# The last batch's output product as token rows, with z added by TensorE, and an order of its own for the last pair of heads

## What was changed

- `output` for the last batch becomes `output_rows`: the pair's attention result is the stationary operand and Wo the moving one, in two products of 128x128 for each pair instead of one of 128x256. The result has positions on the partitions, so that the turn `YT'` of the tail is left out and `finish` reads this bank.
- VectorE's `add_z` of the tail is left out; `rows_of_z` adds z + bo into the same bank by two products with the identity, ahead of all others.
- TensorE's tail has another order: z, pairs 0 to 4, turn of pair 7, attend 6, pair 5, attend 7, pairs 6 and 7. Attend 7 writes into `qk_ps`, which is unused by then, and VectorE, not ScalarE, copies it out.
- In pair 7 of the last step, ScalarE normalises before it does the copies `turned` of pair 6 and `attended` of pair 5. VectorE takes the reciprocals of the two heads apart (`sums0`, `sums1`), the first before the pieces of `b`, the second behind `turned`; GpSimd starts on the first alone.

```diff
@@ -84,10 +84,10 @@
 
 
 FILL = {('pro0', 'xT'): 6, ('pro0', 'mixin'): 7, ('pro0', 'vr2'): 4, ('pro1', 'red'): 13, ('pro1', 'mixin'): 6, ('pro0', 'mix1'): 3, ('pro1', 'xT'): 10, ('pro1', 'scan0'): 6, ('pro0', 'vr3'): 7, ('pro1', 'dec1'): 2, ('pro0', 'takex'): 2, ('pro1', 'xhat2'): 5, ('pro1', 'hrstd'): 7, ('pro0', 'scan3'): 3, ('pro0', 'scan2'): 2, ('pro1', 'vr1'): 1, ('pro1', 'kkrr'): 3, ('pro1', 'mix1'): 2, ('pro0', 'ln1'): 1, ('pro0', 'scan0'): 2, ('pro1', 'vr2'): 3, ('pro0', 'mix0'): 2, ('pro1', 'vr0'): 1}
-SLOTS = {'pe': ['scores', 'a', 'project', 'turn', 'b', 'attend', 'c'], 'act': ['exp0', 'qk', 'exp1', 'a', 'turned', 'b', 'c', 'attended', 'norm'], 'dve': ['max0', 'max1', 'a', 'qk', 'b', 'sums', 'turned', 'c'], 'pool': ['b', 'a', 'norm', 'c'], 'pe0': ['attend6', 'turn', 'project', 'start', 'attend7'], 'act0': ['turned', 'attend6', 'qk', 'start', 'attend7'], 'dve0': ['turned', 'start', 'qk']}
+SLOTS = {'pe': ['scores', 'a', 'project', 'turn', 'b', 'attend', 'c'], 'act': ['exp0', 'qk', 'exp1', 'a', 'turned', 'b', 'c', 'attended', 'norm'], 'dve': ['max0', 'max1', 'a', 'qk', 'b', 'sums', 'turned', 'c'], 'pool': ['b', 'a', 'norm', 'c'], 'pe0': ['attend6', 'turn', 'project', 'start', 'attend7'], 'act0': ['turned', 'attend6', 'qk', 'start', 'attend7'], 'dve0': ['turned', 'start', 'qk'], 'dve_end': ['max0', 'max1', 'a', 'sums0', 'b', 'turned', 'sums1', 'c'], 'act_end': ['exp0', 'exp1', 'a', 'b', 'norm', 'turned', 'attended', 'c']}
 SECTIONS = {
     "pro0": BEFORE["pro0"], "pro1": BEFORE["pro1"], "first": FIRST_ORDER, "loop": ORDER, "pre": ORDER, "last": ORDER,
-    "tail": LATE,
+    "tail": ["Y'", "yst'", "yn'", "OT'"],
 }
 POOL_HEADS = [0]
 ACT_HEADS = [1]
@@ -266,6 +266,7 @@
         pv_s = sem("pv_s")
         rden_s = sem("rden_s")
         attn_s = sem("attn_s")
+        last_pv_s, last_attn_s = sem("last_pv_s"), sem("last_attn_s")
         y_s = sem("y_s")
         stats3, mean3, eps3, rstd3_s, yn_s = (sem(n) for n in ("stats3", "mean3", "eps3", "rstd3_s", "yn_s"))
 
@@ -639,7 +640,8 @@
 
             def normalise(b, p):
 
-                act.wait_ge(rden_s, NP * b + (p + 1))
+                ending = isinstance(b, int) and NP * b + p == NP * B - 1
+                act.wait_ge(rden_s, NP * b + (p + 1) + (1 if ending else 0))
                 for h in ACT_HEADS:
                     for it in range(ET):
                         last = act.activation(prob[:, p % 2, h, it, :], prob[:, p % 2, h, it, :], ACT.Copy,
@@ -695,7 +697,8 @@
                         for name in stages(section, 0, w):
                             stage(section, b, name)
                 for p in range(NP):
-                    for w in SLOTS["act"]:
+                    ending = section == "last" and p == NP - 1
+                    for w in (SLOTS["act_end"] if ending else SLOTS["act"]):
                         if w == "exp0":
                             exps(b, p, 0)
                         if w == "exp1":
@@ -722,9 +725,8 @@
                 stage("pro1", -1, name)
 
             def tail():
+                turned(B - 1, NP - 1)
                 attended("tail", B - 1, NP - 2)
-                turned(B - 1, NP - 1)
-                attended("tail", B - 1, NP - 1)
 
             run_steps(act, step, tail)
 
@@ -948,6 +950,11 @@
                 dve.wait_ge(turn_s, 16 * b + (2 * p + 2))
                 dve.tensor_copy(probT[:, p % 2, 1, :, :], t_ps[1][:, :, :]).then_inc(probT_s[1], 1)
 
+            def last_sums(h):
+                dve.wait_ge(prob_s, 16 * (B - 1) + 2 * NP - 1 + h)
+                par = (NP - 1) % 2
+                dve.reciprocal(rden[:, par, h, :], prob_sum[:, par, h, :]).then_inc(rden_s, 1)
+
             def sums(b, p):
                 dve.wait_ge(prob_s, 16 * b + (2 * p + 2))
                 dve.reciprocal(rden[:, p % 2, :, :], prob_sum[:, p % 2, :, :]).then_inc(rden_s, 1)
@@ -957,15 +964,13 @@
                 ps, free = scratch(section, b, "Y'")
                 dve.wait_ge(zres_s, b)
                 dve.tensor_tensor(y_sb[:, :], ps[:, 0:E], zres[:, :], ALU.add).then_inc(free, 1)
-                if section == "tail":
-                    return
                 dve.wait_ge(free, use(section, "Y'", b)[2] + 1)
 
                 dve.tensor_copy(carrier[:, 1:2], carrier[:, 0:1]).then_inc(y_s, 1)
 
             def finish(section, b):
 
-                bank, ready, before = use(section, "YT'", b)
+                bank, ready, before = use(section, "Y'" if section == "tail" else "YT'", b)
                 if section == "tail":
                     dve.wait_ge(scr_ready, ready)
                     rows = scr[bank][:, 0:E].rearrange("p (t n) -> p t n", t=ET)
@@ -984,7 +989,7 @@
                 dve.wait_ge(rstd3_s, b)
                 rows = yn
                 if section == "tail":
-                    rows = scr[use(section, "YT'", b)[0]][:, 0:E].rearrange("p (t n) -> p t n", t=ET)
+                    rows = scr[use(section, "Y'", b)[0]][:, 0:E].rearrange("p (t n) -> p t n", t=ET)
                 for t in range(ET):
                     last = dve.tensor_scalar(yn[:, t, :], rows[:, t, :], mv3[:, t, 0:1], rstd3[:, t:t + 1],
                                              ALU.subtract, ALU.mult)
@@ -1053,7 +1058,10 @@
                     if w == "qk":
                         qk_out(b, 0)
                 for p in range(NP):
-                    for w in SLOTS["dve"]:
+                    ending = section == "last" and p == NP - 1
+                    for w in (SLOTS["dve_end"] if ending else SLOTS["dve"]):
+                        if w in ("sums0", "sums1"):
+                            last_sums(int(w[4]))
                         if w == "max0":
                             maxes(b, p, 0)
                         if w == "max1":
@@ -1073,7 +1081,8 @@
 
             def tail():
                 turned(B - 1, NP - 1)
-                add_z("tail", B)
+                dve.wait_ge(last_pv_s, 1)
+                dve.tensor_copy(attnT[:, NP - 1, :], qk_ps[:, 0, :]).then_inc(last_attn_s, 1)
                 finish("tail", B)
                 finish_normed("tail", B)
                 store_out("tail", B)
@@ -1377,14 +1386,44 @@
                     read(section, b, f"V{p // 4}0")
                     read(section, b, f"V{p // 4}1")
 
+            def output_rows(pairs):
+
+                ps = scr[use("tail", "Y'", B)[0]]
+                for p in pairs:
+                    if p == NP - 1:
+                        pe.wait_ge(last_attn_s, 1)
+                    else:
+                        pe.wait_ge(attn_s, NP * (B - 1) + p + 1)
+                    for t in range(ET):
+                        last = pe.matmul(ps[:, t * P:(t + 1) * P], attnT[:, p, t * P:(t + 1) * P], wo1_sb[:, p, :],
+                                         start=False, stop=(p == NP - 1 and t == ET - 1))
+                return last
+
+            def rows_of_z():
+
+                pe.wait_ge(zres_s, B)
+                ps = scratch("tail", B, "Y'")
+                for t in range(ET):
+                    pe.matmul(ps[:, t * P:(t + 1) * P], zres[:, t * P:(t + 1) * P], ident[:, :], start=(t == 0), stop=False)
+
+            def attend_last():
+
+                for h in range(2):
+                    pe.wait_ge(probT_s[h], NP * B)
+                for jt in range(ET):
+                    for h in range(2):
+                        last = pe.matmul(qk_ps[h * DH:(h + 1) * DH, 0, :], v1_sb[:, jt, NP - 1, h * DH:(h + 1) * DH],
+                                         probT[:, (NP - 1) % 2, h, jt, :], start=(jt == 0), stop=(jt == ET - 1))
+                last.then_inc(last_pv_s, 1)
+
             def tail():
+                rows_of_z()
+                output_rows(range(NP - 3))
+                turn_probs(False, B - 1, NP - 1)
                 attend(False, B - 1, NP - 2)
-                turn_probs(False, B - 1, NP - 1)
-                output("tail", B, range(NP - 2))
-                attend(False, B - 1, NP - 1)
-                output("tail", B, range(NP - 2, NP))
-                read("tail", B, "Y'")
-                turn(scratch("tail", B, "YT'"), y_sb).then_inc(scr_ready, 1)
+                output_rows([NP - 3])
+                attend_last()
+                output_rows([NP - 2, NP - 1]).then_inc(scr_ready, 1)
                 output_turned("tail", B)
 
             pe.wait_ge(setup, START_STEPS)
```

## The program it belongs to

```python
# z: (8, 128, 256) = (batch, d_model, position)
q, k, v = jnp.split(w_heads, 3, axis=1)              # 16 heads of 64, 256 positions
score = jnp.einsum('bndi,bndj->bnij', rq, k) * SCALE
prob = jax.nn.softmax(score, axis=-1)
attn_vec = jnp.einsum('bnij,bndj->bndi', prob, v).reshape(bsz, N_HEAD * D_HEAD, qlen)
attn_out = jnp.einsum('od,bdl->bol', Wo, attn_vec) + bo[None, :, None]
x = attn_out + z
m = jnp.mean(x, axis=1, keepdims=True)
var = jnp.var(x, axis=1, keepdims=True)
out = (x - m) * jax.lax.rsqrt(var + LN_EPS)          # norm over the 128 rows of d_model
```

## The kernel as it stood

| | |
|---|---|
| time, median of 3 runs | 558.25 us (558.08 to 559.24) |
| profiled execution, its own time | 558.1 us |
| its span in the trace | 556.4 us |
| PE busy | 541.4 us (97%) |
| DVE busy | 374.0 us (67%) |
| ACT busy | 357.9 us (64%) |
| POOL busy | 206.6 us (37%) |
| chain that ended last | PE 89%, DVE 4%, POOL 2%, ACT 2% |
| granted clock of PE, mean | 0.998 |

### Profiler output for the unedited kernel

One profiled execution on the slowest core, in us unless ns is written; L12 is line 12 of the kernel. 1 busy time (PEld: TensorE's weight loads), 2 busy tenths in 40 slices (PEclk: granted clock), 3 DMA queues, 4 the chain that ended last, 5 costly groups with the idle time before them and its releaser, 6 DMA issues.

```text
span 556.4 us, 12413 instructions
## 1 busy us (share of the span) xinstructions
PE 541.4 (97%) x4324; PEld 432.4 (78%) x4324; DVE 374.0 (67%) x902; ACT 357.9 (64%) x1091; POOL 206.6 (37%) x238
## 2 busy tenths in 40 slices
PE   8989999999999999999999999999999999999995
PEld 7979777877977788878878778787887777777673
DVE  3766886876688766867668665876778667544652
ACT  1334467765878378764888458764787567856781
POOL 3423382436335252445424263435325152201311
PEclk9999999999999999999999999999999999999999
DMA  6750000000000000000000100000000000000000
GB/s 217 272 240 11 2 1 1 1 21 2 1 1 13 17 0 0 0 28 0 0 0 0 28 0 0 0 28 0 0 0 0 20 1 2 2 11 0 1 11 10
DMA packets 6076, 13.10 MB, mean 24 GB/s; under 512 B 992, under 2 KB 4640, under 8 KB 5280
## 3 DMA queue, kind: packets, MB, share of 16 engines
q1 hardware_dynamic: 6048, 12.72, 6.4%
HBM read 11.67 MB, written 1.05 MB: 23 GB/s over the span
## 4 chain that ended last, share of the span: by engine, by line
PE 89%; DVE 4%; POOL 2%; ACT 2%; issue 2%; POOLq 0%; DVEq 0%; ACTq 0%
PE o_ps L1307 11%; PE qk_ps L1256 11%; PE s_ps L1282 10%; PE qk_ps L1257 10%; PE t_ps L1295 10%; PE scr L1271 9%; PE scr L1107 5%; PE scr L1114 5%; PE scr L1316 4%; PE scr L1201 3%; PE o_ps L1394 2%; PE scr L1144 2%; PE scr L1120 1%; PE scr L1133 1%; PE scr L1208 1%
## 5 line engine op out<-in xcount | busy, mean ns | idle before, releaser
L636 ACT ACTIVATE prob<-s_ps,nmax 128x256 f32<-128x256 f32 x256 | 118.9, 474 | 34.8 <-DVE nmax L945 34.8
L945 DVE TENSOR_REDUCE nmax<-s_ps 128x2 f32<-128x512 f32 x128 | 82.3, 684 | 52.5 <-PE s_ps L1282 52.3
L478 POOL TENSOR_TENSOR prob<-prob,rden 128x512 f32<-128x512 f32 x64 | 66.5, 1040 | 123.7 <-DVE rden L953 123.7
L1256 PE MATMUL qk_ps<-z_sb,wqk_sb 128*128 128x128 f32 x512 | 102.1, 281 | 0.4 <-DVE z_sb L932 0.4
L1257 PE MATMUL qk_ps<-u_sb,wqk_sb 128*128 128x128 f32 x512 | 99.0, 275 | 0.0
L1256 PEld LDWEIGHTS qk_ps<-z_sb,wqk_sb 128*128 128x128 f32 x512 | 78.1, 191 | 5.7 <-issue 1.5
L1257 PEld LDWEIGHTS qk_ps<-u_sb,wqk_sb 128*128 128x128 f32 x512 | 77.7, 192 | 0.0
L442 POOL TENSOR_TENSOR chain<-states,kr_sb 128x512 f32<-128x512 f32 x32 | 41.0, 1284 | 94.7 <-DVE states L836 94.7
L1307 PE MATMUL o_ps<-probT,v_sb 128*64 128x256 f32 x512 | 69.4, 392 | 1.2 <-DVE probT L949 1.0
L1295 PE MATMUL t_ps<-ident,prob 128*128 128x128 f32 x512 | 66.9, 274 | 0.5 <-POOL prob L478 0.5
L628 ACT ACTIVATE q_hi<-qk_ps,cst 128x256 fp32r<-128x256 f32 x64 | 30.4, 474 | 48.5 <-PE qk_ps L1257 48.5
(11 more groups left out here) (156 smaller groups left out, 1019.2 us busy)
## 6 DMA issues: line engine op xcount, KB each, us to landing
l0w_sb<-in_l0w SPq DMA_DIRECT2D x2, 1024.0 KB, 6.1
wqk_sb<-in_wqkv SPq DMA_DIRECT2D x1, 2048.0 KB, 8.6
wqk_sb<-in_winj SPq DMA_DIRECT2D x1, 2048.0 KB, 12.5
x_sb<-in_x SPq DMA_DIRECT2D x8, 128.0 KB, 2.3
u_in<-in_ctx_in SPq DMA_DIRECT2D x8, 128.0 KB, 2.2
wv_sb<-in_wqkv SPq DMA_DIRECT2D x1, 1024.0 KB, 15.1
wv_sb<-in_winj SPq DMA_DIRECT2D x1, 1024.0 KB, 17.9
out_z<-o_sb SPq DMA_DIRECT2D x8, 128.0 KB, 1.7
```

The source lines that it names most:

```text
L478: pool.tensor_tensor(x, x, r, ALU.mult).then_inc(norm_s[h], 1)
L636: last = act.activation(prob[:, par, h, it, :], s_ps[h][:, it, :], ACT.Exp, bias=nmax[:, par, h, it:it + 1], accum_out=prob_sum[:, par, h, ...
L945: dve.tensor_reduce(nmax[:, p % 2, h, :], s_ps[h][:, :, :], AX.X, ALU.max, negate=True).then_inc(max_s, 1)
L1256: pe.matmul(dst, wqk_sb[:, 0, lt, o], z_sb[:, lt * P:(lt + 1) * P], start=True, stop=False)
```

## On the chip

The edit hardly moved the run time (-0.2%).

The changed kernel takes 556.99 us (median of 14 runs, 556.74 to 557.23) beside 558.19 us before: a ratio of 0.998, 95% interval 0.9973 to 0.9987, or 1.2 us less. Beside other runs of the kernel before, it took 556.81 against 558.05 us (ratio 0.9981, 0.9972 to 0.999). It is faster, beyond both intervals, by 1.2 us where the forecast had 1.65 (556.6 for 558.25).

A forecast was written before the change was run, and what follows sets the result against it. TensorE's own stream, then a chain without overlap, was taken to set the end. Terms -1.0 + 0.45 - 1.0, about -1.6 us, and 0.1 from small gaps gave -1.7 us: 556.6 us, between 555.9 and 557.3.

The forecast's parts named there:

- The idle time of about 1.0 us ahead of the tail can be filled: TensorE between attend 5 and attend 6: z and pairs 0 to 4 fill 1.01 us idle, stream starts 1.0 us sooner.
- The add and the turn leave the chain, about 1.0 us: Behind TensorE's last products: VectorE's add and the turn, with handovers about 1.0 us, drop out of the chain.
- z costs two small products, 0.45 us: TensorE's tail: the two identity products for z cost what one large product does, adding 0.45 us.
- Turning the product round is free, as two 128x128 products take as long as one of 128x256: Last batch's output product: small products every 0.22 us, large ones about 0.45 each, so the turned form adds nothing.
- The forecast's rival: Output products on TensorE: small ones take 0.45 us each, nine pairs add 4 us, 560.6 us; chance of slower 0.03.
- Filling small gaps in the stream gives 0.1 us more: TensorE's final stream: filling its gaps of tenths of a microsecond may save 0.1 us more, making -1.7 us.
- Pair 7's new order on ScalarE and VectorE is neutral: Last pair: norm still ends near 543.4 us, pair 6's copy near 544.1, TensorE busy until about 544.4; no stall.

## Review

### Why the prediction was right, and 0.4 us too generous

**The main cause.** The last batch's end is a stream on TensorE and then a chain without overlap. The change starts the stream 1.08 us sooner, in time in which TensorE had stood idle, and takes VectorE's add and TensorE's turn, 0.96 us, out of the chain. The stream itself grows by 0.83 us. With the order of TensorE's tail changed alone, the kernel took 557.16 us against 558.08; with only rows and z by the identity, 557.24 against 558.08; with both, 556.99 against 558.19. In the traces the stretch from the start of attend 5 to the norm's statistics is 9.99 us before, 9.15 with the order alone, 9.14 with the rows alone, 8.78 with both. The two halves do not add up to 1.69 us, because z's two products are free in the idle time only as long as nothing else fills it: with both in place, leaving z out brought the stretch from 8.78 to 8.34 us. The last 0.04 us came with pair 7's own bank and order; with them undone the stretch was 8.74 us.

**Point by point.**

- *The idle time of about 1.0 us ahead of the tail can be filled.* Right: 1.08 us, since pairs 0 to 4 wait for nothing.
- *The add and the turn leave the chain, about 1.0 us.* Right: 0.96 us.
- *z costs two small products, 0.45 us.* Right: 0.44 us, measured by leaving z out.
- *Turning the product round is free, as two 128x128 products take as long as one of 128x256.* Nearly: in a stream a small one takes 0.111 to 0.112 us for each of its two records and a large one 0.216, so eight pairs cost 0.11 us more, as measured with the rows alone. The pace of two small ones had been held against a mean of six large ones that held one group's edges. The forecast's rival, in which each small product takes the 0.45 us of a large one, did not come.
- *Filling small gaps in the stream gives 0.1 us more.* Wrong in sign, and the step that failed. What the forecast took for gaps in the stream are mostly no waits: in the kernel before, the last record of the group of six begins at 547.07 us and attend 7 0.31 us behind it, where inside the group the distance is 0.22. Such a loss stands where attend's products and the others meet, and the new order makes them meet more often. The sum of the terms was 1.55 us; it was rounded to 1.6 and this step made it 1.7. The new order cuts the stream into more groups, and that costs 0.24 us (with the order alone, 1.08 us of idle time was filled and the stretch shrank by 0.84). The product of pair 5, put alone between attend 6 and attend 7, holds 0.65 us instead of 0.45; moved into the first group, with no product fewer, it made the stretch 0.27 us shorter.
- *Pair 7's new order on ScalarE and VectorE is neutral.* Right: with it and the new bank undone the kernel took 556.74 us against 556.99 and 556.81, and the stretch was 8.74 against 8.78 us. The slack was larger than thought: ScalarE's copy of pair 6 ended at 543.68 us, not near 544.1, and TensorE asked for it at 544.60. Attend 7's result is copied by VectorE in 0.42 us, where ScalarE took 0.38; that is the 0.04.

Put together: 1.08 + 0.96 - 0.44 - 0.24 - 0.11 - 0.04 = 1.21 us, the stretch's 1.21 and the time's 1.2. By runs it is 0.84 for the order alone and 0.85 for the rows alone, less 0.44 for z and 0.04 for bank and order of pair 7.

**How a group's edges look.** The records of pair 5 in the changed kernel, from timelines of stretches short enough to keep them apart, so that one record can stand in two lines (PEld is the weight load; a line with "x2" to "x4" begins with the record at the time shown):

```profile
546.58 0.38 PE L1398 MATMUL scr<-wo_sb,attnT 128*128 128x128 f32 x1
...
546.58 0.30 PEld L1398 LDWEIGHTS scr<-wo_sb,attnT 128*128 128x128 f32 x2 [0.38 <-issue]
...
546.69 0.30 PEld L1398 LDWEIGHTS scr<-wo_sb,attnT 128*128 128x128 f32 x2
...
546.80 0.50 PE L1398 MATMUL scr<-wo_sb,attnT 128*128 128x128 f32 x3
...
547.02 0.28 PE L1398 MATMUL scr<-wo_sb,attnT 128*128 128x128 f32 x1
...
547.22 0.20 PEld L1415 LDWEIGHTS qk_ps<-probT,v_sb 128*64 128x64 f32 x4
...
547.23 0.44 PE L1415 MATMUL qk_ps<-probT,v_sb 128*64 128x256 f32 x2
```

In a stream of small products the records follow each other every 0.11 us. Here the first begins at 546.58 us and the second at 546.80, behind a weight load that began at 546.69; the last begins at 547.02, but attend 7 only at 547.23, with a load of its own that began at 547.22. Each edge costs 0.1 us. The Trainium skill, page "TensorE: Matmul & The Clock Gate", section "Step-by-step: what each phase is for", says that the next weights load while the current product runs, pulled ahead of it where the row groups do not conflict or the load goes to the background weight buffer. The trace agrees within a stream, where each load begins with the record before its own, and shows both edges of a group without that overlap. The Trainium skill, same page, section "LDWEIGHTS (loading the stationary operand)", puts a load at its number of columns over 1.2, an estimate of 107 ns for 128 columns. The trace has the two loads at the edge 0.11 us apart (546.58 and 546.69), which fits the estimate; the record of one such load is 0.19 us long, which does not.

That it is the load that sets this time is read from the order of the records; no run changed the load alone. One more place speaks for it: inside the last group of the changed kernel, where pair 7's product waits for its copy and no shape changes, the first record behind the wait begins at 548.84 us and the next at 549.05, again 0.21 us and not 0.11. Why the load is not ahead at the edges is open. All of them lie where the stationary operand changes between 128*64 and 128*128, and no run tells this change apart from the load.

**What stays open.** Differences of 0.2 us in the median cannot be put down to an edit: the changed kernel itself came out at 556.99 and 556.81 us beside different runs of the kernel before. Pair 5's 0.27 us is seen in the trace and not in the time. Executions also differ in parts that no edit touched. Behind the statistics, the turn back took 0.44 us in the changed kernel's first trace and 0.69 in its second, and what is left behind the output's copy took 2.1 us in most traces and 3.1 in that of the kernel with pair 5 in the first group. What makes these differ is not shown.

```profile
551.79 0.69 PE L1337 MATMUL scr<-ident,y_sb 128*128 128x128 f32 x2 [2.75 <-DVE y_sb L994]
```

### What to carry to other kernels

Where one engine's stream sets the end of a kernel, price a new order by three things: the idle time it fills, the work it adds, and the number of groups into which it cuts the stream; here a lone short product between two others cost 0.2 us beyond its own time. Work moved into idle time is free only once, so two changes that use the same idle time bring less together than apart. When the effect is near the scatter of the times, compare the trace from a common event to a common event: here that stretch repeated to 0.01 us in the one kernel that was traced twice, where its median moved by 0.18.

### What was not expected of the hardware

A product of 128x128 in fp32 keeps its pace with a new stationary operand each time, here the attention results: 0.112 us a record, against 0.216 for 128x256, at a granted clock of 0.998 or 0.999 over the span. It is the edges that cost, about 0.1 us on entering and 0.1 on leaving a group next to the 128*64 products of attend, the same for small products (0.65 us for a pair of 0.45) and large ones (0.63 for one of 0.43). The change from the turn of pair 7 to the output product, in the kernel before, shows no such edge: its first record follows the last of the turn in 0.11 us.
